# Expert weights of two pairs and the second biases issued before the last image's row moves

## The diff under test

The loads of pairs 7 and 8 and the load of `b2q` are issued right behind that of pair 6, when the last image's projection is done and before its four row moves. Before, pairs 7 and 8 followed those moves, and `b2q` came after the outputs of two pairs. `b2q` is also declared ahead of the last weight buffer, which places both elsewhere in memory.

```diff
-        wbuf += [sb(f"wbuf{u}", [128, 2 * WIDE]) for u in range(OWN, NW)]
+        wbuf += [sb(f"wbuf{u}", [128, 2 * WIDE]) for u in range(OWN, NW - 1)]
+        b2q = sb("b2q", [128, SJ, EMB])
+        wbuf += [sb(f"wbuf{NW - 1}", [128, 2 * WIDE])]
...
-        b2q = sb("b2q", [128, SJ, EMB])
...
                                 sp.wait_ge(proj_ready, B)
                                 load_w(sp, OWN + 2)
+                                load_w(sp, OWN + 3)
+                                load_w(sp, OWN + 4)
+                                sp.dma_start(b2q[:, :, :], b2_in).then_inc(b2_loaded, 16)
                         if i - 1 < STORED:
                             store_combine(sp, i - 1)
                 for k in range(4):
                     move_xs(sp, B - 1, k)
 
-                for p in range(OWN + 3, NW):
+                for p in range(OWN + 5, NW):
                     load_w(sp, p)
                 for p in range(PAIRS):
-                    if p == 2:
-                        sp.dma_start(b2q[:, :, :], b2_in).then_inc(b2_loaded, 16)
                     if p + NW < PAIRS:
                         sp.wait_ge(Y_ready, p + 1)
                         load_w(sp, p + NW)
```

## What the kernel has to compute

```python
phi_n = phi * jax.lax.rsqrt(jnp.sum(jnp.square(phi), axis=0, keepdims=True) + EPS_NORM)
logits = jnp.einsum('bmd,npd->bmnp', x, phi_n)          # 198 tokens, 64 experts x 16 slots
D = jax.nn.softmax(logits, axis=1)
C = jax.nn.softmax(logits.reshape(bsz, m, n * p), axis=-1)
Xs = jnp.einsum('bmd,bmnp->bnpd', x, D)                 # dispatch
hdn = _layernorm(Xs, ln_g[:, None, :], ln_b[:, None, :])
hdn = jnp.einsum('bnpd,ndh->bnph', hdn, w1) + b1[:, None, :]
hdn = jax.nn.gelu(hdn, approximate=False)
Ys = jnp.einsum('bnph,nhd->bnpd', hdn, w2) + b2[:, None, :]
Y = jnp.einsum('bsd,bms->bmd', Ys.reshape(bsz, n * p, d), C)   # combine
```

## Baseline

| | |
|---|---|
| median of 3 runs | 476.94 us (476.09 to 479.7) |
| profiled execution | 477.26 us, span 475.5 us (slowest core; the cores 469.4 to 475.5) |
| busy: PE, VectorE, ScalarE, GpSimd | 95%, 70%, 49%, 18% |
| move of `xs` to `ein`, 192 KB | x32, median 2.6 us to landing |
| weights of a pair, 1152 KB | x32, median 14.0 us to landing |

### One profiled run, no edit

One profiled execution on the slowest core, in us unless ns is written; L12 is line 12 of the kernel. 1 busy time (PEld: TensorE's weight loads), 2 busy tenths in 40 slices (PEclk: granted clock), 3 DMA queues, 4 the chain that ended last, 5 costly groups with the idle time before them and its releaser, 6 DMA issues.

```text
span 475.5 us, 10061 instructions; the slowest of 8 cores (469.4 to 475.5 us)
## 1 busy us (share of the span) xinstructions
PE 453.5 (95%) x3898; PEld 420.2 (88%) x3898; DVE 334.0 (70%) x874; ACT 233.7 (49%) x584; POOL 83.7 (18%) x102
## 2 busy tenths in 40 slices
PE   8899999999999999999989879899999998999997
PEld 7788888888898898988878669899999998999996
DVE  3597998988979889898965558775686667445211
ACT  1346476785767858678593443334244242443000
POOL 1150105014050050410500041301102102000000
PEclk9899999999999999999998989999999999999999
DMA  8610001713514033120296529999999999981011
GB/s 200 214 53 3 0 1 51 205 39 118 165 52 137 1 86 103 43 95 1 63 272 218 157 59 274 320 320 283 301 288 298 284 344 291 246 207 51 28 41 34
DMA packets 20647, 70.69 MB, mean 149 GB/s; under 512 B 2456, under 2 KB 13576, under 8 KB 16376
## 3 DMA queue, kind: packets, MB, share of 16 engines
q1 hardware_dynamic: 19352, 68.83, 49.0%
q10 hardware_dynamic: 1248, 1.22, 1.1%
HBM read 51.34 MB, written 6.08 MB: 121 GB/s over the span
## 4 chain that ended last, share of the span: by engine, by line
PE 82%; DVE 10%; ACT 3%; DMA 3%; issue 1%; SPq 0%; POOL 0%; DVEq 0%; ACTq 0%
PE ps L1321 12%; PE ps L1289 10%; PE ps L1415 9%; PE ps L829 9%; PE ps L500 5%; PE ps L412 5%; PE ps L1302 5%; PE ps L761 5%; PE ps L452 4%; PE ps L536 3%; PE ps L803 3%; PE ps L766 3%; PE ps L1271 2%; PE ps L521 2%; DVE S L668 2%; DMA posb<-in_pos 2%
## 5 line engine op out<-in xcount | busy, mean ns | idle before, releaser
L1333 ACT ACTIVATE hid<-ps,b1T 128x128 f32<-128x128 f32 x192 | 53.1, 375 | 86.4 <-PE ps L1321 47.4
L578 ACT ACTIVATE S<-S,mn 99x99 f32<-99x99 f32 x192 | 61.8, 408 | 8.6 <-DVE mn L674 8.6
L1321 PE MATMUL ps<-wbuf,hid 128*128 128x192 f32 x384 | 65.2, 326 | 0.0
L1321 PEld LDWEIGHTS ps<-wbuf,hid 128*128 128x128 f32 x384 | 62.0, 190 | 0.2 <-ACT hid L1333 0.2
L1143 POOL TENSOR_TENSOR Td<-LT,tok_bc 128x396 f32<-128x396 f32 x32 | 36.2, 1161 | 105.1 <-ACT tok_bc L849 105.1
L1289 PE MATMUL ps<-xs,wbuf 128*128 128x128 f32 x384 | 50.6, 282 | 1.2 <-issue 1.2
L1370 DVE TENSOR_SCALAR xs<-ps,gT,bT 128x128 f32<-128x128 f32 x96 | 32.1, 403 | 26.8 <-PE ps L1271 26.8
L829 PE MATMUL ps<-xn,E 99*128 99x193 f32 x256 | 48.1, 336 | 2.3 <-ACT E L871 1.8
L1289 PEld LDWEIGHTS ps<-xs,wbuf 128*128 128x128 f32 x384 | 46.9, 194 | 3.5 <-issue 1.5
L829 PEld LDWEIGHTS ps<-xn,E 99*128 99x128 f32 x256 | 42.4, 192 | 4.1 <-ACT E L871 2.4
L885 ACT ACTIVATE xs<-ps,rz 128x192 f32<-128x192 f32 x64 | 23.4, 417 | 32.3 <-DVE rz L954 32.3
(11 more groups left out here) (128 smaller groups left out, 801.6 us busy)
## 6 DMA issues: line engine op xcount, KB each, us to landing
wbuf<-in_w SPq DMA_DIRECT2D x32, 1152.0 KB, 14.0
ein<-xs SPq DMA_DIRECT2D x32, 192.0 KB, 2.6
combine_scratch<-Td SPq DMA_DIRECT2D x6, 792.0 KB, 4.8
ein<-ys SPq DMA_DIRECT2D x24, 193.0 KB, 14.7
wbuf<-in_xT SPq DMA_DIRECT2D x7, 594.0 KB, 8.0
wbuf<-combine_scratch SPq DMA_DIRECT2D x4, 792.0 KB, 16.1
LT<-combine_scratch SPq DMA_DIRECT2D x2, 792.0 KB, 19.6
cys<-ys SPq DMA_DIRECT2D x8, 193.0 KB, 12.3
```

The costliest lines, as they stand in the source:

```text
L578: p = act.activation(s, s, ACT.Exp, bias=mn[:, t, n:n + 1], scale=-1.0)
L1321: mm = pe.matmul(ps[:, out_bank(p), u * EMB:(u + 1) * EMB], hid[p % 2][:, u, c, :], ew2[p % NW][:, u, c, :], start=(c == 0), stop=(c == HC ...
L1333: g = act.activation(hid[p % 2][:, u, m, :], ps[:, hidden_bank(p, u), m * 128:(m + 1) * 128], ACT.Gelu, bias=b1T[:, m, 2 * p + u:2 * p + u ...
```

## On the chip

Run time went up by 1.9%.

The changed kernel takes 484.68 us (median of 4 runs, 483.78 to 486.77), against 476.51 us for the kernel before beside it: a ratio of 1.0187 with a 95% interval of 1.0146 to 1.0227 (the two medians alone give 1.017). It is slower by 8.2 us. The prediction was 481.0 us, in a range from 476.5 to 484.0.

The account below looks back on a forecast made before the run. The prediction took the chain from the last image's row moves through VectorE to TensorE as setting the pace, then TensorE's own time. Sum: 476.9 + 5.1 + 0.3 - 1.2 = 481.1 us; predicted 481.0, range 476.5 to 484.0.

Parts of the forecast that it names:

- how long the loads hold the move back: Ahead of the last image's row moves, 4.33 MB at 302 GB/s take 14.3 us; the expert stage starts 5.1 us later.
- the move waits because it lies behind the loads in one queue: The last image's first move does not pass the loads ahead of it; it lands near 280.2 instead of 275.09 us.
- the way to the other side: Last image's move shares engines with the weights: start shifts under a microsecond, late wait goes, 476.3 us; no separate chance.
- The clock: At the expert stage's start TensorE idles longer and may run at the lower clock: an estimated 0.3 us more.
- Given back: Later in the experts, the weight stream has some 10 us more lead; TensorE's 1.20 us wait at 401.49 us goes.

## Review

### Why the prediction was wrong

The cause is what was named: bulk loads issued ahead of a small move on which the next stage hangs. With the same loads put behind the moves the kernel took 477.8 us, level with the kernel before (ratio 1.0011, 0.9969 to 1.0053), and VectorE's wait for the first move of the last image fell from a mean of 9.2 to 1.2 us. The direction held and the size did not, and one step of the mechanism was told too simply.

- **The step that failed: how long the loads hold the move back.** The prediction let the 4.33 MB take 14.3 us at 302 GB/s, the rate of the full queue in the kernel before, after a start of about 1 us, for which it gave no working, so that they were through 15.4 us after the first issue; the move landed 0.7 us later, and the stage began 5.1 us late. Measured, as means of the eight cores, the last load landed 18.4 us after the first issue (16.2 to 20.9) and the move, as forecast, 0.7 us behind it, at 19.1 us. VectorE's wait was 8.06 us longer than before. So the time of the loads was taken 3.0 us too short, because the rate of the full middle was taken for that of a whole burst. On the slowest core both ends are seen: 141 GB/s for the first 3 to 4 us, and a DMA share of 0.19 for the last 4 us, in which nothing but the end of the loads and the moves is left to do. Of the 80 packets that moved rows in those 4 us, 72 have the 1536 bytes of a row of the moves. The Trainium skill, page "DMA: Bandwidth & Descriptors", section "Why a DMA increments its semaphore by 16 and not by 1", says that the engines of one transfer finish independently and that only the full count means that all has landed. The trace agrees: from 279 to 282 us as much as one engine of the 16 is at work (a share of 0.06 to 0.08), and the wait goes on.

- **What fewer bytes took.** From the first issue to the landing of the last load, means of eight cores: 6.1 us for one pair of weights (1.18 MB, the kernel before), 9.4 us with the biases (1.97 MB), 15.7 us for three pairs (3.54 MB), 18.4 us for all (4.33 MB). That is 2.2, 2.9, 4.0 and 4.1 us more than the bytes take at 302 GB/s, so what is missing grows with the burst and is not one fixed price. How much of it is the start, the tail or a lower rate on the way is open: the cores differ by more than 4 us. The move landed at 11.0, 11.5, 16.5 and 19.1 us. It is itself issued at 7.6 us and landed 3.4 us later with one pair of weights ahead of it, so the biases alone nearly fit (476.6 us, level with the kernel before) and two more pairs do not (483.0 us). One more pair alone was not run.

- **Told too simply: that the move waits because it lies behind the loads in one queue.** With the four moves issued by ScalarE into its own queue, the kernel still took 482.8 us, and VectorE's mean wait was 6.9 us. So the order within the queue is worth about 2.3 of the 8.1 us; the rest stays where the move only shares the 16 engines with the loads. The move had no packet for 4 us after its issue; in the next 6 us its queue moved 199 packets beside 233 of the loads, whose rows are four to six times as long (6144 and 9216 bytes to 1536). The Trainium skill, page "DMA: Bandwidth & Descriptors", section "Queues, rings and completion order", says that an engine goes round its queues packet by packet; the near equal counts fit that, the first 4 us do not show it. This also answers the way to the other side that the prediction named, a move that shares the engines and starts the stage under a microsecond late: here sharing left it 5.7 us late.

- **The clock: right in kind, too small.** TensorE idled 12.33 us on the slowest core, where it had idled 1.89 on the slowest core before, and then ran at 0.50 of the clock (1.2 GHz) until 290 us. On the slowest core before it fell too, but for less long (a mean of 0.63 from 280 to 284 us). From the start of the statistics to the second pair's first products it took 11.84 us on average over the cores and 10.76 before: 1.08 us more, where 0.3 was allowed without a working.

- **Given back: right.** TensorE's later wait, 0.99 us on average over the cores before, is gone on all of them; 1.2 was forecast from the slowest core. It goes with the pairs: with both pairs ahead and the biases behind it was 0.26 us on average, with the biases alone ahead 0.93, with all behind 1.14. That the wait is for a weight load is inferred from this; the trace names no releaser.

With the measured terms, 476.5 + 8.06 + 1.08 - 0.99 = 484.7 us, and 484.7 was measured. The terms are means of the cores of one profiled execution each and the time is that of the slowest core, so the last tenths agree by luck. The wait and the give-back were tested by runs; the clock was read from the traces alone. Why the second queue's first packet came only 4 us after its issue stays open.

### What to carry to other kernels

Before a bulk load is put ahead of a small transfer that gates the next stage, set the time at which that transfer would land without it (11.0 us after the first issue here) against the time in which the loads themselves land. That is longer than the bytes at the full rate: here by 2.2 us for 1.18 MB and by 4.1 us for 4.33 MB. Idle DMA time in a profile is no gift if a latency-critical transfer comes at its end. A second queue did not protect that transfer here, it saved 2.3 of 8.1 us; putting the loads behind the moves took the whole loss away.

### What the runs showed of the hardware that was not expected

A 192 KB move in a second queue took 8.4 to 10.8 us to land beside a full load stream in the first (eight cores), against 3.2 to 3.9 us for the same move in the kernel before. A burst ends thin: on the slowest core the last 4 us ran at 40 GB/s, after 14 us at 312, and for the last 3 of them about one engine's worth of the 16 was busy.
